# A decoder layer on one core: split stack transfers, an earlier last projection, and a shared rounding of the down input

## What was changed

Key stacks and query stacks are loaded by separate functions. In a step where a stack needs queries made in that step, the queue issues the keys, stores the queries' needed half, issues the queries, and stores the rest at the end of the step. In the drain the exponentials use three PSUM banks in turn instead of two. The last batch's output projection is split by halves of its input: one half of two tiles is multiplied during the drain, the rest tile by tile into four banks, and VectorE adds tile by tile. The sigmoids of the clip factors move into the drain, and two copies of a scalar are gone from each whole maximum. In the down stage ScalarE rounds tiles 1 and 2, VectorE tiles 0 and 3; VectorE adds the residual of tile 0, which GpSimd did; the first down products start with the first group of columns; the last tile is scaled in two halves and normalised by VectorE instead of ScalarE.

```diff
     add(("c", B - 1, 3), tasks=[(4, 12, ("ln2", B - 2))])
-    add(tasks=[(2, 15, ("wprep", 2))])
-    add()
-    add(tasks=[(0, 8, ("wo", B - 1)), (9, 9, ("ln2", B - 1))])
+    add(at=[(5, ("c2T", B - 1, 0)), (9, ("first_half", B - 1))], tasks=[(2, 15, ("wprep", 2))])
+    add(at=[(2, ("sigmoids",))])
+    add(at=[(0, ("c2T", B - 1, 1)), (1, ("second_half", B - 1))]
+        + [(2, ("last_x1", B - 1, t)) for t in range(NT)] + [(3, ("x2stats", B - 1, t)) for t in range(NT)],
+        tasks=[(4, 4, ("ln2", B - 1))])
     return groups, steps
...
+        DRAIN_T, DRAIN_BANKS, WO_BANKS = TG * (len(groups) - 2) + TG // 2, (3, 4, 0), (1, 2, 0, 3)
+        def exp_bank(T):
+            return EXP_BANKS[T % len(EXP_BANKS)] if T < DRAIN_T else DRAIN_BANKS[(T - DRAIN_T) % len(DRAIN_BANKS)]
+        def left_bank(T):
+            if T < DRAIN_T + len(EXP_BANKS):
+                return T + 1 - len(EXP_BANKS)
+            return T + 1 - len(DRAIN_BANKS) if T >= DRAIN_T + len(DRAIN_BANKS) else 0
...
-            def load_stack(n):
+            def stored(x, n):
                 kind, b, g = groups[n]
-                for x in "qk":
-                    w = qk_at[(x, kind, b, g // 2)]
-                    sp.wait_ge(parts_stored[w % 2], 16 * (w // 2 + 1))
+                w = qk_at[(x, kind, b, g // 2)]
+                sp.wait_ge(parts_stored[w % 2], 16 * (w // 2 + 1))
+            def load_keys(n):
+                kind, b, g = groups[n]
+                slot, h = n % RING, GH * (g % 2)
+                stored("k", n)
                 if n >= RING:
                     sp.wait_ge(exp_scores, TG * (n - RING + 1))
...
                for part, (lo, hi) in enumerate(((0, 3), (3, 5), (5, 6))):
                     k_rows = parts_d[("k", kind)][b, g // 2, part, :, h:h + GH, :]
                     sp.dma_start(KS[lo * DH:hi * DH, slot, :, :],
                                  k_rows.unsqueeze(0).broadcast_to((hi - lo, DH, GH, S)))\
                         .then_inc(stack_loaded[slot], 16)
+            def load_queries(n):
+                kind, b, g = groups[n]
+                slot, h = n % RING, GH * (g % 2)
+                stored("q", n)
+                q_rows = parts_d[("q", kind)][b, g // 2, :, :, h:h + GH, :].rearrange("a d h n -> (a d) h n")
+                for lo, hi in ((0, 3), (3, 5), (5, 6)):
+                    sp.dma_start(QS[lo * DH:hi * DH, slot, :, :], q_rows[0:(hi - lo) * DH, :, :])\
+                        .then_inc(stack_loaded[slot], 16)
+            def load_stack(n):
+                load_keys(n)
+                load_queries(n)
...
-                urgent = any(("low", x, groups[n][0], groups[n][1], groups[n][2] // 2) in jobs
-                             for n in s.stacks for x in "qk")
-                if urgent:
-                    store_parts(jobs)
-                for n in s.stacks:
-                    load_stack(n)
+                now = [("low", "q", *groups[n][0:2], groups[n][2] // 2) for n in s.stacks]
+                now = [job for job in now if job in jobs]
+                if now:
+                    for n in s.stacks:
+                        load_keys(n)
+                    store_parts(now)
+                    for n in s.stacks:
+                        load_queries(n)
+                else:
+                    for n in s.stacks:
+                        load_stack(n)
                 for what, b in s.fetch:
                     fetch(what, b)
-                if not urgent:
-                    store_parts(jobs)
+                store_parts([job for job in jobs if job not in now])
             for tc in range(TC):
-                sp.wait_ge(y_made, tc + 1)
+                if tc < TC - 1:
+                    sp.wait_ge(y_made, tc + 1)
+                else:
+                    sp.wait_ge(last_y_made, 1)
                 sp.dma_start(out[tc * 512:(tc + 1) * 512, :].rearrange("(t p) n -> p t n", p=P),
...
             for tc in range(TC):
-                if tc == 0:
-                    pool.wait_ge(y_scaled, tc + 1)
-                    rows = y[:, tc, :, :]
-                    g.tensor_tensor(rows, rows, x2[:, NT * tc:NT * tc + NT, :], ALU.add).then_inc(y_summed, 1)
                 inverse_deviation()
+                if tc == TC - 1:
+                    break
...
                     s_.activation(oT[:, :], ps[:, PV_BANK, :], ACT.Copy).then_inc(o_copied, 1)
+                elif what == "sigmoids":
+                    act.wait_ge(loaded["masks"], 16 * 2)
...
-                    act.wait_ge(h_rounded, len(H_GROUPS) * (tc - 1) + i + 1)
+                    if tc < TC - 1:
+                        act.wait_ge(h_rounded, len(H_GROUPS) * (tc - 1) + i + 1)
+                    else:
+                        act.wait_ge(last_h_rounded, i + 1)
                     s_.activation(h_int[0:m, lo:hi, cols], h_all[0:m, lo:hi, cols], ACT.Copy, bias=-MAGIC)\
                         .then_inc(h_ints, 1)
-            for tc in range(1, TC):
+            def rounded(tc):
+                for lo, hi in H_GROUPS:
+                    m, cols = ISZ[lo], slice(tc * 512, (tc + 1) * 512)
+                    s_.activation(h_all[0:m, lo:hi, cols], h_all[0:m, lo:hi, cols], ACT.Copy, bias=MAGIC,
+                                  scale=scal[0:m, 8:9]).then_inc(h_rounded, 1)
+            act.wait_ge(h_scale_made, 1)
+            for tc in range(1, TC - 1):
+                rounded(tc)
                 integers(tc)
-            for tc in range(TC):
+            integers(TC - 1)
+            for tc in range(TC - 1):
                 act.wait_ge(shift_y_made, tc + 1)
...
                         .then_inc(side_free[u % 2], 1)
+                elif what == "last_x1":
+                    b, t = job[1:]
+                    if t == 0:
+                        dve.wait_ge(x1_biased, b + 1)
+                    dve.wait_ge(last_wo_full, t + 1)
+                    leave(v.tensor_tensor(x1[:, b % 2, t, :], ps[:, WO_BANKS[t], 0:H], x1[:, b % 2, t, :], ALU.add))
+                elif what == "sigmoids":
+                    dve.wait_ge(f_exp, 1)
+                    link(v.tensor_scalar(sig[:, :], sig[:, :], 1.0, None, ALU.add))
+                    leave(v.reciprocal(sig[:, :], sig[:, :]))
                 elif what == "x2stats":
                     b, t = job[1:]
-                    used(dve, *[unit[("wo", b, i)] for i in range(NT // 2)])
+                    if b < B - 1:
+                        used(dve, *[unit[("wo", b, i)] for i in range(NT // 2)])
+                    elif t == 0:
+                        settle()
                     statistics(x1[:, b % 2, :, :], t)
...
-                link(v.tensor_reduce(scal[:, 0:1], amax[:, cols], AX.X, ALU.max))
-                v.tensor_copy(scal[:, 1:2], scal[:, 0:1]).then_inc(f_top, 1)
+                v.tensor_reduce(scal[:, 0:1], amax[:, cols], AX.X, ALU.max).then_inc(f_top, 1)
                 dve.wait_ge(f_bank, 2 * which + 1)
                 link(v.tensor_reduce(scal[0:1, 2:3], ps[0:1, 6, 0:P], AX.X, ALU.max))
-                link(v.tensor_scalar(scal[0:1, 3:4], scal[0:1, 2:3], sig[0:1, which:which + 1], 1.0 / QMAX,
-                                     ALU.mult, ALU.mult))
-                v.tensor_copy(scal[0:1, 4:5], scal[0:1, 3:4]).then_inc(f_top, 1)
+                v.tensor_scalar(scal[0:1, 3:4], scal[0:1, 2:3], sig[0:1, which:which + 1], 1.0 / QMAX,
+                                ALU.mult, ALU.mult).then_inc(f_top, 1)
                 dve.wait_ge(f_bank, 2 * which + 2)
-                link(v.tensor_copy(scal[:, dst:dst + 1], ps[:, 7, 0:1]))
-                link(v.reciprocal(scal[:, dst + 1:dst + 2], scal[:, dst:dst + 1]))
+                leave(v.tensor_copy(scal[:, dst:dst + 1], ps[:, 7, 0:1]))
+                link(v.reciprocal(scal[:, dst + 1:dst + 2], ps[:, 7, 0:1]))
             settle()
-            dve.wait_ge(f_exp, 1)
-            link(v.tensor_scalar(sig[:, :], sig[:, :], 1.0, None, ALU.add))
-            link(v.reciprocal(sig[:, :], sig[:, :]))
             dve.wait_ge(x2_max, B)
             whole_max(slice(0, B), 0, 5)
...
-            def round_h(tc):
+            v.tensor_scalar(out_row[:, :], down_row[:, :], scal[:, 7:8], None, ALU.mult).then_inc(h_scale_made, 1)
+            def round_h():
                 for lo, hi in H_GROUPS:
...
+                    rows = ISZ[lo]
+                    h, ints = h_all[0:rows, lo:hi, 0:512], h_int[0:rows, lo:hi, 0:512]
+                    link(v.tensor_scalar(h, h, scal[0:rows, 8:9], MAGIC, ALU.mult, ALU.add))
+                    link(v.tensor_scalar(ints, h, -MAGIC, -QMAX - 1.0, ALU.add, ALU.max))
+                    v.tensor_scalar(ints, ints, QMAX, None, ALU.min).then_inc(h_clipped, 1)
             def clip_h(tc):
...
-            round_h(0)
-            round_h(1)
-            clip_h(1)
-            round_h(2)
-            for tc in range(TC):
+            def scale_rows(tc):
                 dve.wait_ge(down_full, tc + 1)
...
+                o = ps[:, 0:NT, 0:H] if tc == 0 \
```

(118 more changed lines are left out.)

## The program it belongs to

```python
def _layernorm(x): return (x - mean(x)) / sqrt(var(x) + 1e-5)
def _act_fake_quant(x, clip):
    scale = sigmoid(clip) * max(abs(x)) / 127
    return clip_to(round(x / scale), -128, 127) * scale      # one scale for the whole tensor
# x, context: 4 batches x 512 rows x 256; 16 heads of 16
def self_attention(x):      # no output projection
    g = sigmoid(x @ Wg + bg);  log_pen = log(penalty(g, |i - j|))
    return softmax(q @ k.T / 4 + log_pen) @ v
def cross_attention(x, context):
    return softmax(q @ k.T / 4 + mask * -1e9) @ v @ Wo + bo
def ffn(x):                 # inner width 704, weights rounded by row
    xq = _act_fake_quant(x, clip_x)
    h = _act_fake_quant(silu(xq @ gate.T) * (xq @ up.T), clip_down)
    return h @ down.T
x = _layernorm(x + self_attention(x))
x = _layernorm(x + cross_attention(x, context))
x = _layernorm(x + ffn(x))
```

## Baseline

| | us |
|---|---|
| median of 3 runs (lowest, highest) | 842.1 (839.75, 845.77) |
| the profiled execution, its time | 842.73 |
| the profiled execution, its span | 840.9 |
| PE busy | 670.0 (80%) |
| DVE busy | 617.0 (73%) |
| ACT busy | 482.6 (57%) |
| POOL busy | 329.7 (39%) |

### Its profile

One profiled execution on the slowest core, in us unless ns is written; L12 is line 12 of the kernel. 1 busy time (PEld: TensorE's weight loads), 2 busy tenths in 40 slices (PEclk: granted clock), 3 DMA queues, 4 the chain that ended last, 5 costly groups with the idle time before them and its releaser, 6 DMA issues.

```text
span 840.9 us, 10699 instructions
## 1 busy us (share of the span) xinstructions
PE 670.0 (80%) x3348; PEld 266.7 (32%) x3350; DVE 617.0 (73%) x1576; ACT 482.6 (57%) x800; POOL 329.7 (39%) x417
## 2 busy tenths in 40 slices
PE   6078879998489799998997998987784999846663
PEld 3043224433122243452233433422221243223231
DVE  2988976696399876678977665687883678538996
ACT  3215566656247968545587794545564676835543
POOL 6106757567165414655642155464213001001314
PEclk9588999999699999999999999998998899997965
DMA  3531260401412322222122223322105210000002
GB/s 99 155 120 42 93 153 24 107 19 34 107 41 67 89 65 80 79 63 65 41 78 80 60 78 79 96 84 68 48 4 124 62 45 6 3 1 0 2 0 100
DMA packets 34887, 53.85 MB, mean 64 GB/s; under 512 B 4368, under 2 KB 25872, under 8 KB 34832
## 3 DMA queue, kind: packets, MB, share of 16 engines
q1 hardware_dynamic: 32912, 51.61, 21.7%
q10 hardware_dynamic: 1920, 1.57, 1.2%
HBM read 36.91 MB, written 14.68 MB: 61 GB/s over the span
## 4 chain that ended last, share of the span: by engine, by line
PE 40%; DVE 23%; POOL 11%; ACT 9%; DMA 8%; issue 7%; SPq 2%; ACTq 0%; POOLq 0%; DVEq 0%
PE ps L1465 9%; PE ps L1441 7%; POOL probs L668 7%; PE ps L1421 7%; DVE dist L949 6%; PE ps L1408 5%; PE ps L1324 4%; ACT probs L853 4%; DMA KS<-parts_kc 2%; PE ps L1401 2%; DMA xT<-in_xT 2%; DMA QS<-mT 2%; POOL parts L699 1%; PE ps L1445 1%; PE ps L1446 1%
## 5 line engine op out<-in xcount | busy, mean ns | idle before, releaser
L1421 PE MATMUL ps<-KS,QS 96*128 96x512 bf16 x512 | 200.8, 395 | 70.9 <-DVE mx L949 34.7
L853 ACT ACTIVATE probs<-ps 128x512 f32<-128x512 f32 x256 | 149.2, 597 | 142.2 <-PE ps L1446 109.1
L668 POOL TENSOR_TENSOR probs<-probs,penT 128x512 f32<-128x512 f32 x128 | 169.7, 1345 | 127.2 <-ACT probs L853 127.2
L1441 PE MATMUL ps<-QS,KS 108*128 108x512 bf16 x512 | 199.2, 389 | 19.4 <-ACT probs L853 13.4
L949 DVE CUSTOM_DVE_ANT_0 dist<-ps,lp 128x512 bf16<-128x512 f32 x256 | 169.6, 685 | 58.3 <-PE ps L1421 54.3
L853 ACT ACTIVATE probs<-ps,mask_col 128x512 f32<-128x512 f32 x256 | 167.2, 689 | 61.6 <-PE ps L1441 58.2
L949 DVE CUSTOM_DVE_ANT_0 dist<-ps,mask_rest 128x512 bf16<-128x512 f32 x192 | 126.9, 684 | 46.8 <-PE ps L1421 46.5
L1421 PEld LDWEIGHTS ps<-KS,QS 96*128 96x128 bf16 x512 | 50.6, 99 | 219.8 <-DVE mx L949 124.8
L1441 PEld LDWEIGHTS ps<-QS,KS 108*128 108x128 bf16 x512 | 50.5, 99 | 99.0 <-ACT probs L853 64.0
L1465 PE MATMUL ps<-probs,v_s 128*32 128x512 f32 x512 | 68.6, 607 | 15.5 <-POOL probs L668 15.5
L1465 PE MATMUL ps<-probs,v_c 128*32 128x512 f32 x512 | 69.7, 617 | 0.9 <-ACT probs L853 0.9
(11 more groups left out here) (186 smaller groups left out, 948.7 us busy)
## 6 DMA issues: line engine op xcount, KB each, us to landing
parts_qs<-parts SPq DMA_DIRECT2D x8, 384.0 KB, 2.7
parts_ks<-parts SPq DMA_DIRECT2D x8, 384.0 KB, 2.9
QS<-parts_qs SPq DMA_DIRECT2D x16, 192.0 KB
KS<-parts_ks SPq DMA_DIRECT2D x16, 192.0 KB
parts_kc<-parts SPq DMA_DIRECT2D x8, 384.0 KB, 2.6
parts_qc<-parts SPq DMA_DIRECT2D x8, 384.0 KB, 2.7
QS<-parts_qc SPq DMA_DIRECT2D x16, 192.0 KB
KS<-parts_kc SPq DMA_DIRECT2D x16, 192.0 KB
```

The costliest lines, as they stand in the source:

```text
L668: g.tensor_tensor(probs[:, T % NP, :], probs[:, T % NP, :], penT[:, MUL_KT.index(kt), :], ALU.mult)\
L853: s_.activation(probs[:, T % NP, :], ps[:, EXP_BANKS[T % len(EXP_BANKS)], :], ACT.Exp, bias=bias)\
L1421: mm(ps[:, MAX_BANKS[(TG * n + i) % AHEAD], :], QS[0:SK, slot, j, t * P:(t + 1) * P], KS[0:SK, slot, j, :], start=True, stop=True).then_in ...
L1441: ins = mm(o, KS[0:SM, slot, j, kt * P:(kt + 1) * P], QS[0:SM, slot, j, :], start=True, stop=not logged)
```

## Expected

The prediction saw removable time in attention's stack stalls and the serial tail: 12 + 9 + 2 + 3 + 3.5 + 6 = 35.5 us, giving 806.6 us. It forecast 809 us, as freed waits are seldom paid in full; range 799 to 823 us.

## On the chip

| | before | after |
|---|---|---|
| median of 4 runs, us (lowest, highest) | 843.36 (839.75, 845.77) | 815.91 (814.79, 818.3) |
| profiled execution, us | 842.73 | 818.3 |
| its span, us | 840.9 | 816.5 |

The account below looks back on a forecast made before the run.

Parts of the forecast that it names:

- 12 us at the first place: Start of the first cross group: keys leave early, queries follow the first store, so the stack wait shrinks; 12 us.
- 9 at the last: Start of the last cross group: the same earlier landing of keys and queries; 9 us.
- 2 for matmuls at the lower clock: Matmuls that ran at the lower clock after the stack stalls in attention would speed up; 2 us.
- the order of the stores: At both places, queries behind only the first store land about 7.5 and 4.5 us earlier by the stores alone.
- the 9.70 us that the chain waits for keys: Chain's wait for keys at a cross group's start; some more gain because half the bytes are gone from behind the queries.
- Drain: Last steps of attention: a third bank hides most of ScalarE's 0.63 us gaps in five or six rounds; 3 us.
- Projection, sigmoids and copies: Last output projection: a quarter done early, adds by tile, a transpose, sigmoids and copies off the path; 3.5 us.
- Down stage: Last stage: VectorE loses two roundings, gains an add; earlier down products, last tile in halves, shorter end; 6 us.
- The strongest way to fail: Early keys hold up the first query store and ScalarE starves down products: about 844 us; chance of within 1% 0.05.

## Afterwards

### Why the prediction was right on the direction and 7 us too low

The forecast was 809 us, from a sum of 35.5 us; the kernel took 815.91 us, 27.45 us less than the 843.36 us beside it.

**Main cause: the split stack transfers.** At the two places where a cross group starts with queries made in the same step, TensorE had waited 10.21 and 12.63 us for a stack's keys. Sending the keys early, only the needed query store ahead of the queries, and the other store behind them was to give 12 us at the first place, 9 at the last, and 2 for matmuls at the lower clock, 23 in all. With this part alone the kernel took 824.44 us against 845.26, 20.8 us less, three quarters of the whole. In the profiled executions of the full change 10.28 and 10.55 us went in the stretches with the two places. The granted clock rose with it, from 0.77 to 0.94 in the 30 us around the first place (from 200 us on) and from 0.80 to 0.95 in the 35 us at the last (from 635 us on), and the stretches include what that gave. So the 12 us and its part of the 2 us for the clock were together 10.28 us. At the last place 12.63 us became 1.14 us, but a wait of 2.08 us for the row shifts took its place. Their transfer, of 48 KB, took 4.78 us beside a stack's and the down weights' transfers, and 2.50 us in the drain, where the queue sent nothing else; that the others held it up was not tried.

**What the mechanism is.** The forecast put 12 of these us on the order of the stores, by taking off all of the 7.87 and 4.91 us for the pair, and 9 on the keys. That step was wrong. The needed store still goes ahead, and the queries still wait 2.54 us for it, so the order alone lets the stack leave only 5.4 and 2.5 us earlier, 7.9 us in all. With only the needed store put first, the two stretches fell by 4.88 and 3.0 us, which is that sum, and the kernel took 10.0 us less. With only the keys sent early, and both stores still ahead, the stretches fell by 7.86 and 9.4 us and the kernel by 13.4 us. The intervals of these two times overlap; the waits, 22.84 us in all, fell by 8.6 and by 17.1 us, and rank the keys first.

The keys were slow because of their form, a source repeated two or three times as the outermost dimension. Sent copy by copy, the same bytes in the same order, they let the kernel before take 827.66 us against 845.2, 17.5 us less, 11.6 us of it in the two stretches of the profiled executions. The first product then came 2.6 us after the last key issue, not 9.3 us. The forecast took the 9.70 us that the chain waits for keys for a matter of bytes and order and did not ask why 384 KB of keys took so long.

The Trainium skill, page "DMA: Bandwidth & Descriptors", section "Why a DMA increments its semaphore by 16 and not by 1", says that the number of engines a transfer is split over is the largest up to 16 that divides the slowest dimension (of a size other than 1) of both source and destination. By that rule a leading dimension of three or two copies leaves three or two engines and a transfer of 16 rows gets 16. The traces agree: around the end of the first wait, with keys still on their way, the 16 engines of the kernel before were busy by a mean share of 0.18 to 0.19 and then 0.13. That is about three and two of sixteen, an estimate from the share, as no row here names the engines. Copy by copy, the share was 0.98 in the 3 us up to the first product.

**Drain, 3 us forecast, 1.64 us measured.** The drain is the last steps of attention, where a third PSUM bank was to take away ScalarE's gaps between exponentials. Three banks do let ScalarE run without gaps, 3.17 us for five exponentials at the end. But the gap of 0.63 us behind the first four and the row shifts' transfer (2.50 us) in the drain's first half stayed, and so did the wait of 0.87 us for the last exponentials. The drain also took in a copy of 0.59 us and four products of 1.03 us that had been behind it. No run undid the banks alone; this is read from the traces.

**Projection, sigmoids and copies, 3.5 us forecast, 1.25 us measured.** Most of this term failed. It stood for a last output projection multiplied partly during the drain, and for sigmoids and copies of a scalar off the path. The sigmoids and copies gave their part, 0.76 us in the stretch with the first whole maximum and 0.49 us in the second (2.12 us from its last reduction to the scaled row, where it was 2.61). The projection gave nothing: 8.30 us from the division to the variances before, 8.32 after. Its second half ran at half clock. The granted clock, 1.0 through 724 to 726 us, was 0.50 (1.2 GHz) from 728 us, and the first four products took 1.94 us, which took 1.13 us in a kernel whose clock stayed at 1.0. With fewer transposes and products in hand, TensorE had been busy 1.68 of the 4 us before that, in pieces, no wait over 0.90 us. With the projection in its old form and all else as in the kernel after, the clock stayed at 1.0 there and the kernel took 815.47 us, no more than with the split. With 32 products that nobody reads in TensorE's waits the clock stayed at 1.0 too, and the stretch took 6.65 us. The whole kernel took 813.75 us, too near 815.91 to count by itself. Taking work off TensorE cost it the clock that made the rest fast. The stretch with the gate and up products, which the change left alone, took 0.64 us more in spite of the 0.49 us in it. The granted clock was 0.50 for its first 11 us or so, where it had been about 8; what part that had was not tried.

The Trainium skill, page "TensorE: Matmul & The Clock Gate", Part 1, says that the throttled state is the default and activity releases it. By that, useless products can pay; this case's fillers agree, with 1.0 in place of 0.50.

**Down stage, 6 us forecast, 6.36 us measured.** VectorE was taken for the limit, and roundings were moved off it. The size was right, and the moves are in the trace: VectorE lost two roundings of 2.32 us and gained an add of 1.21 us, and the last activation of 2.07 us became 1.38 us on VectorE. With the whole old stage put back in the kernel after, the stage took 39.41 us again and not 33.06, and the kernel 821.98 us. That shows the stage as a whole; what each of its moves gave was not tried.

**The strongest way to fail** was that early keys hold up the first query store and that ScalarE, with rounding and integers both, starves the down products. Neither came about. The issue of that store took 0.38 us and the queries followed 2.55 us after its start; VectorE's one wait for ScalarE's integers in the down stage was 0.25 us.

### What to carry to other kernels

When a chain waits long for a small transfer, ask first what form it has, and try it without a repeated outer dimension, before reordering the queue: here that one edit alone gave 17.5 us, and the reordering 20.8; the two were not tried together. When a store is taken off the path, count what stays of the wait for the one that is still needed. Size a stall by the engine's own idle time at that point, and look at what becomes due right behind it. Work taken off TensorE in a serial tail is only worth its time if the granted clock holds; read the clock in that stretch.

### What the hardware showed that was not expected

- Three transfers of 192, 128 and 64 KB, the first two with a repeated source, had landed about 9.3 us after the last one's issue ended; as six of 64 KB each without repetition, after 2.6 us.
- The granted clock fell from 1.0 to 0.50 with no wait of TensorE longer than 0.90 us in the 4 us before; with 32 products of 128 columns put into these waits it stayed at 1.0 there.
- A transfer of 48 KB of row shifts took 2.50 us with nothing else sent, and 4.78 us beside a stack's and the down weights'.
